# Layer two's edge pass of a graph network: the eight adds of a group in a row, the remaining masks behind them

**Trace summary.** The page is one execution under the profiler, slowest core; times in us unless marked ns, Lnnn a source line. Parts: engine busy times, 40 slices in busy tenths (PEclk is TensorE's granted clock), DMA queues, the critical chain, the costliest instruction groups (busy, mean ns, idle before and its releaser), DMA issues.

```text
span 8194.7 us, 105099 instructions
## 1 busy us (share of the span) xinstructions
PE 5086.2 (62%) x25856; PEld 3340.8 (41%) x25856; DVE 5183.9 (63%) x17135; ACT 2016.9 (25%) x3703; POOL 4885.3 (60%) x5045
## 2 busy tenths in 40 slices
PE   5665556666557777789999883542573542754532
PEld 3444443333333334444444442542443532434532
DVE  7787567777668888820000196862696853797745
ACT  6666653444425565520000100000100000000000
POOL 6777747777566666600000177777677776677774
PEclk8777767777677777799999955765656765656756
DMA  6555556777424455578788623421223421234321
GB/s 178 164 156 155 155 157 196 205 198 203 132 89 178 176 189 181 182 256 291 270 302 290 224 75 117 119 75 37 77 89 117 122 58 35 79 114 123 94 52 32
DMA packets 728927, 1217.08 MB, mean 149 GB/s; under 512 B 109340, under 2 KB 547085, under 8 KB 714832
## 3 DMA queue, kind: packets, MB, share of 16 engines
q1 hardware_dynamic: 552716, 847.76, 31.0%
q0 software_dynamic: 161120, 311.32, 14.6%
q10 hardware_dynamic: 14688, 53.48, 1.7%
HBM read 865.31 MB, written 346.85 MB: 148 GB/s over the span
## 4 chain that ended last, share of the span: by engine, by line
POOL 49%; PE 21%; issue 20%; DVE 7%; ACT 1%; DVEq 1%; DMA 1%; SPq 0%; POOLq 0%; ACTq 0%
POOL RO L997 27%; POOL RO L967 18%; PE PS L1505 13%; PE PS L1462 3%; PE PS L1442 3%; POOL nd L980 2%; POOL at_first L973 2%; DVE acc L1941 1%; DVE shared L2056 1%; DVE cut_row L2056 1%; DVE bn L2055 1%; ACT H L1122 1%; POOL acc L1014 1%; ACT PS L1123 0%; PE PS L1349 0%
## 5 line engine op out<-in xcount | busy, mean ns | idle before, releaser
L997 POOL DMA_INDIRECT RO<-table,src_t x2346 | 2244.2, 957 | 1997.9 <-DMA table<-H 1247.1
L967 POOL DMA_INDIRECT RO<-table,src_t x2346 | 2298.5, 980 | 1100.5 <-issue 729.3
L1941 DVE TENSOR_TENSOR acc<-acc,PS 128x128 f32 x3910 | 1107.0, 283 | 1061.7 <-PE PS L1545 748.7
L1545 PE MATMUL PS<-RO 128*128 128x128 f32 x3060 | 689.6, 416 | 1165.5 <-DMA RO<-table,src_t 1141.9
L1545 PEld LDWEIGHTS PS<-RO 128*128 128x128 f32 x3060 | 636.9, 317 | 1210.1 <-DMA RO<-table,src_t 1188.4
L2156 DVE TENSOR_SCALAR RO<-PS,loc_t,shared 128x128 f32<-128x128 f32 x2346 | 953.1, 408 | 0.3
L1462 PE MATMUL PS<-RO 128*128 128x128 f32 x3128 | 647.0, 392 | 391.7 <-DMA RO<-table,src_t 376.5
L1462 PEld LDWEIGHTS PS<-RO 128*128 128x128 f32 x3128 | 618.6, 300 | 478.6 <-DMA RO<-table,src_t 454.2
L1122 ACT ACTIVATE H<-PS 128x392 f32<-128x392 f32 x784 | 390.7, 498 | 494.2 <-PE PS L1442 482.3
L2055 DVE TENSOR_SCALAR bn<-work,shared 128x128 bf16<-128x128 int16 x1567 | 434.1, 277 | 103.5 <-PE PS L1442 80.9
L1262 ACT ACTIVATE small<-small 128x49 f32<-128x49 f32 x3 | 0.7, 245 | 2013.3 <-DVE small L2402 2013.3
(11 more groups left out here) (382 smaller groups left out, 8604.3 us busy)
## 6 DMA issues: line engine op xcount, KB each, us to landing
GT<-adjacency SPq DMA_DIRECT2D x126, 1792.0 KB, 7.2
adjacency<-H SPq DMA_DIRECT2D x98, 1568.0 KB
RO<-adjacency SPq DMA_DIRECT2D x42, 1792.0 KB, 7.2
RO<-table,src_t POOLq DMA_INDIRECT x4692, 3.2
staged<-RO ACTq DMA_DIRECT2D x102, 512.0 KB
H<-staged SPq DMA_DIRECT2D x102, 512.0 KB, 3.7
soft_rows<-shared SPq DMA_DIRECT2D x196, 256.0 KB
H<-soft_rows SPq DMA_DIRECT2D x98, 512.0 KB, 3.9
```

Of the source, the lines that this page charges most:

```text
L967: pool.indirect_dma_start(rows[:, h * HT + j, :], None, table[k % 2], at(src_t[:, t:t + 1]))\
L997: pool.indirect_dma_start(rows[:, g % 2 * HT + j, :], None, table[k % 2], at(src_t[:, t:t + 1]))\
L1545: last = mm(PS[:, o:o + D], block[:, j * D:(j + 1) * D], onehot[:, h * HT + j, :], start=True, stop=True)
L1941: tt(at, at, window_at(k, c, j), ALU.add).then_inc(added[h], 1 if j < n - 1 else HT - n + 1)
```

**Starting point.**

| | before |
|---|---|
| median of 3 runs | 8200.4 us (8199.71 to 8201.25) |
| the profiled execution's own time | 8196.53 us |
| its span | 8194.7 us |
| PE busy | 5086.2 us (62%) |
| DVE busy | 5183.9 us (63%) |
| ACT busy | 2016.9 us (25%) |
| POOL busy | 4885.3 us (60%) |

**Computes.**

```python
def _sage_layer(x, src, dst, Wl, Wr, bias, n_nodes):
    msg_sum = jax.ops.segment_sum(x[src], dst, num_segments=n_nodes)
    cnt = jax.ops.segment_sum(jnp.ones((src.shape[0], 1), x.dtype), dst, num_segments=n_nodes)
    mean = msg_sum / jnp.maximum(cnt, 1.0)
    return mean @ Wl + x @ Wr + bias
...
for i in range(N_LAYERS - 1):          # N_LAYERS = 3: layers 2, 3 and 4 of the kernel
    x = _sage_layer(x, src, dst, W_agg[i], W_root[i], b[i], n)
    x = jax.nn.relu(x)
x = _sage_layer(x, src, dst, W_agg[-1], W_root[-1], b[-1], n)
```

**Patch.** From group 9 of layer two's pass on, the function that makes masks between the adds is no longer handed to `add_group`. The six masks ahead of a group are made as before, then the eight adds follow one another, then come the remaining 11 or 12 masks of the group. Nothing else is changed: the same instructions with the same operands, in another order on VectorE.

```diff
@@ -2071,8 +2071,7 @@
                     begun, ended = steps_by(c - 1), steps_by(c)
                     if c >= STEP_FROM:
                         masks_to(begun + LEAD)
-                        add_group(2, c, c * HT,
-                                  lambda j: masks_to(begun + LEAD + (ended - begun - LEAD) * (j + 1) // HT))
+                        add_group(2, c, c * HT)
                         masks_to(ended)
                     else:
                         add_group(2, c, c * HT)
```

**Effect.** Run time went up by 1.4%.

| | before | after |
|---|---|---|
| median | 8200.83 us (8199.71 to 8210.19, 4 runs) | 8314.49 us (8307.44 to 8326.67, 4 runs) |
| ratio to before, 95% interval | | 1.0138 (1.012 to 1.0155) |
| span of the profiled execution | 8194.7 us | 8324.0 us |
| DVE busy, whole kernel | 5183.9 us | 5240.3 us |
| POOL waiting for the products, in the stretch | 207.2 us | 320.4 us |

What follows compares the result with a forecast made beforehand. The prediction took VectorE to bound the 89 groups. Dearer adds, 138 us, less 81 us of hidden waits gave about 57 us, taken as 50 us: 8250 us, with a range of 8205 to 8305 us.

Steps and rivals of the forecast that it cites:

- the stretch: The 89 groups between 2387 and 3516 us on which the change acts, 1128 us in all, 12.7 us a group.
- adds in a row cost VectorE about 138 us more: In the 89 groups, eight adds take 3.15 us instead of 1.60: 1.55 us more a group, 138 us if nothing absorbs it.
- VectorE bounds the stretch: In the 89 groups VectorE idles for TensorE only 1.3 us a group; TensorE and ScalarE live from its masks.
- that 81 us of it would be absorbed: VectorE's waits ahead of masks, 0.9 us a group, would all be hidden while adds run: 81 us off the added time.
- the full ring: Waits ahead of masks, 80.9 us, come mostly just after adds begin: six masks made ahead fill the ring, TensorE only starting.
- the way to the other side: Time level at 8195 us if waits ahead of adds vanish too and TensorE returns 20 us; within 0.2%: chance 0.16.

**Why the time rose by 114 us and not by 50 us.**

**The main cause** is the wait from add to add within VectorE. Each add of a group waits for the one before it. Between masks that wait has long been met and an add costs VectorE 0.20 us; in a row it is served in full, and with the accumulator's offset read from a register it is 0.42 us from add to add, of which 0.10 us go away with a fixed address. Eight in a row take 3.15 us up to the next instruction's start, where eight between masks cost 1.6 us. With the waits taken out, and each add at a fixed address of its own so that none needs another's result, the kernel with adds in a row took 8143 us and the one with adds between masks 8151 us; with fixed addresses and the waits kept, 8248 us and 8180 us. The order's other effects are smaller and nearly cancel: in this pair without waits, the kernel with adds in a row waits 14 us longer ahead of the first add of a group, and loses 25 us less at register loads.

The trace agrees with what the Trainium skill says on the page Perfetto Trace Analysis, in the section "DVE / Act Engine Instruction (TENSOR_ADD, Activation, etc)": an instruction first waits for its semaphores in a queue, its update is pushed at the end that the profiler reports, and has yet to propagate. Adds in a row with fixed addresses had 0.02 us between the end of one add, 0.30 us long, and the start of the next; without the wait they overlapped and started 0.20 us apart.

**Right: adds in a row cost VectorE about 138 us more.** The prediction had 1.55 us a group over 89 groups from the rows of the kernel before. Summed over VectorE's starts in the two traces the adds went from 141 us to 280 us, up by 139 us. With the register loads for the masks taken out of both kernels, so that no load could absorb it, the two orders stood 147 us apart in the medians, and 140 us from first to last mask.

**Right in the main: VectorE bounds the stretch.** It is not alone. With the 102 us of idle time at register loads taken out, the kernel before was only 79 us shorter from first to last mask, since VectorE's waits for the products ahead of the adds grew from 37 us to 71 us.

**Wrong: that 81 us of it would be absorbed.** This is the step that failed. The sum was 138 us less 81 us, or 57 us, taken as 50 us. The prediction read 80.9 us of waits ahead of masks as the full ring, a wait for TensorE, and held that the adds in a row would hide all of it. The reading was wrong and the size too. The ring was never full: each mask started 1.1 us or more after its slot was free. The waits stood only at every eighth mask, where eight registers are loaded, and the mask started 0.39 us after the load had ended. With the registers loaded only once the kernel with adds between masks fell from 8199 us to 8124 us and the idle time from 101.6 us to 1.0 us. A register load takes the sequencer 0.60 us at the median and up to 2.2 us. With adds in a row that don't wait for one another the same 196 loads showed only 2.1 us of idle time, so the engine's work can hide them; in the changed kernel, with the waits, they still cost 59 us: 44 us were absorbed, not 81 us.

**Missed: what the new order adds.** The stretch's sum by VectorE's starts, start to start, from the two traces:

| | change, us |
|---|---|
| adds, to the start of what follows | +139.1 |
| ahead of every eighth mask (register load) | -46.1 |
| ahead of the first add of a group | +16.4 |
| behind a mask step, up to the next step, add or one-hot matrix | +7.3 |
| the two masks of one step | -4.9 |
| sum | +111.8 |

The first to last mask grew by 111.8 us. The prediction put the last three at nothing; together they are 19 us. So of the 55 us or so by which the stretch exceeds the sum of 57 us, 35 us are the absorption that did not come and 19 us are these terms.

**Wrong: the way to the other side.** The prediction held that VectorE's waits for TensorE, 115 us, could all go, and the time stay at 8195 us. Of these the 34 us ahead of adds grew to 54 us. They are true waits: after the change nearly every first add of a group that came after idle time started 0.13 us behind the end of the last product. The products of a group come on TensorE after the mask matmuls of the group before, and those waited for VectorE's masks for 379.5 us in place of 223.4 us; GpSimd, which waits for the same products, did so for 320.4 us in place of 207.2 us. That late masks make the products late is argued from this order and not shown by a run: with the register loads taken out of both kernels, adds in a row waited less for products than adds between masks, 60 us against 71 us. The other 81 us were no waits for TensorE.

**What to carry to other kernels.**

A chain of dependent instructions on one engine is cheap as long as other work of that engine stands between its links: here it hid 0.22 us a link. Before a wait in the profile is counted as absorbed, see at which instances it stands; a wait that stands at every eighth instruction is not the full ring, even if the releaser named is the ring's other end, and the time at which the slot was freed settles it. A register load can hide behind the engine's work, as it did with adds in a row that don't wait for one another (2.1 us of idle time at 196 loads), but here waits within the engine, long met or not, brought it to light: in such a kernel price it as work of the engine. Loading in larger or earlier pieces should save it; the runs show only that one load in place of 196 saves 75 us in the kernel before.

**What the runs showed of the hardware that was not expected.**

- A 128x128 f32 add on VectorE costs 0.20 us from start to start without a wait for the one before, 0.32 us with it at a fixed address, and 0.42 us with it at an address from a register: in the chain of waits the sequencer's step of 0.05 us stands between the end of one add and the start of the next, and at a fixed address it is gone.
- A load of eight registers on VectorE's sequencer took 0.593 us at least and 0.60 us at the median, but over 0.7 us in 82 of 196 cases before the change and up to 2.2 us after it; what makes it long stays open. The Trainium skill gives about 600 ns as the floor of such a load (DMA: Bandwidth & Descriptors, section "Latency and other measured facts"); the least and the median here agree.
- A met wait is not free for what comes behind it: with adds between masks and at fixed addresses, taking away the waits of adds 2 to 8 for the add before, long met, took the idle time at register loads from 86.0 us to 27.2 us, and the kernel from 8180 us to 8151 us.
- With TensorE waiting longer for masks (379.5 us in place of 223.4 us), its granted clock fell from 0.74 in 2390 to 3510 us before to 0.68 in 2400 to 3630 us after, both between the two levels of 1.2 and 2.4 GHz, and the median mask matmul went from 338 ns to 506 ns. It followed from the waits between adds: with these taken out of the adds in a row, at fixed addresses, the clock was 0.75 and the median 338 ns again, and with them kept it was 0.69. How much of the 16 us more ahead of the first adds comes from the slower matmuls was not separated.
